# Output halves, quarter stores and all biases on ScalarE in a pairwise field interaction kernel

### What is the reference?

```python
row_idx, col_idx = np.triu_indices(16, k=1)
p = emb_inputs[:, row_idx]          # (2048, 120, 256)
q = emb_inputs[:, col_idx]
out = jnp.einsum('bpe,pef->bpf', p, weight) * q + bias
```

### What does the change do?

- The output buffer keeps its size, but is a ring of 12 halves (128 x 512) instead of 6 tiles. A plain output takes two neighbouring halves; each quarter of a Strassen pair takes one. In a Strassen turn the halves are numbered in the order in which they are written: C11, C22, plain first half of the rows, C12, C21, plain second half.
- Each quarter of a Strassen pair has its own bias instruction and its own 256 KB store. C11 and C22 are biased and stored in their own turn, C12 and C21 in the next one.
- The biases that GpSimd added go to ScalarE, in the turn after; GpSimd has only weights left.

```diff

@@ -19,7 +19,7 @@
 BANK = 512
 TILES = COLS // BANK
 SLOTS = FIELDS - 1
-STAGES = 6
+STAGES = 12
 WARMERS = 20
 HI, LO = 0, 1
 PRODUCTS = ((HI, HI), (HI, LO), (LO, HI))
...
@@ -96,8 +96,8 @@
             turn = Turn(row, k, Unit(plain, blk, i, seconds.pop(0)), s)
             plain += 1
             turn.period = k - leads(row) if s else None
-            turn.tile = tile
-            tile += 4 if s else 2
+            turn.half = half
+            half += 8 if s else 4
             if turns:
                 turn.before = turns[-1]
                 if k > 0:
...
@@ -156,6 +155,39 @@
 def borrows(turn):
     return not periods(turn.row) and turn.plain.n % 2 == 1
+
+
+C11, C22, C12, C21 = 0, 1, 4, 5
+PARTS = {C11: (0, 0), C22: (1, 1), C12: (0, 1), C21: (1, 0)}
+
+
+def plain_half(turn, m):
+    return turn.half + ((2, 6) if turn.strassen else (0, 2))[m]
+
+
+def stores_to(slot):
+
+    starts = [h for t in TURNS for h in [plain_half(t, 0), plain_half(t, 1)] +
+              ([t.half + part for part in PARTS] if t.strassen else [])]
+    return sum(h % STAGES == slot for h in starts)
+
+
+FREED_BY = {}
+
+
+def count_stores():
+    counts, holder = [0] * STAGES, [None] * STAGES
+    for t in TURNS:
+        plain = [(plain_half(t, m), 2) for m in range(CHUNKS)]
+        single = [(t.half + part, 1) for part in PARTS] if t.strassen else []
+        for h, length in sorted(plain + single):
+            FREED_BY[h] = sorted({holder[(h + k) % STAGES] for k in range(length)} - {None})
+            counts[h % STAGES] += 1
+            for k in range(length):
+                holder[(h + k) % STAGES] = (h % STAGES, counts[h % STAGES])
+
+
+count_stores()
 def next_has_t(turn):
@@ -180,7 +212,7 @@
         s_raw = sbuf("s_raw", [P, 3, P], F32)
         w_strassen = sbuf("w_strassen", [P, 2, 7, P], F32R)
         biases = sbuf("biases", [P, PAIRS * CHUNKS], F32)
-        staged = sbuf("staged", [P, STAGES, COLS], F32)
+        staged = sbuf("staged", [P, STAGES, BANK], F32)
         p5 = sbuf("p5", [P, BANK], F32)
         sums = ctx.enter_context(nc.psum_tensor("sums", [P, CHUNKS, COLS], F32))
         parts = ctx.enter_context(nc.psum_tensor("parts", [P, 4, BANK], F32))
...
@@ -256,20 +295,21 @@
                 sp.dma_start(fields[:, slot_of(f)], x_cols[:, f, :, block_cols(0)]).then_inc(slot_landed[slot_of(f)], 16)
             def store_plain(turn, m):
-                u, o = turn.plain, turn.tile + (2 if turn.strassen else 0) + m
-                sp.wait_ge(biased[m], u.n + 1)
-                sp.dma_start(out_cols[:, u.pair, m, block_cols(u.blk)], staged[:, o % STAGES]
-                             ).then_inc(stored[o % STAGES], 16)
+                u, h = turn.plain, plain_half(turn, m) % STAGES
+                sp.wait_ge(biased, CHUNKS * u.n + m + 1)
+                sp.dma_start(out_cols[:, u.pair, m, block_cols(u.blk)], plain_stage(turn, m)).then_inc(stored[h], 16)
+
+            def store_part(turn, part, count):
+                u, h = turn.strassen, (turn.half + part) % STAGES
+                m, t = PARTS[part]
+                sp.wait_ge(s_biased, 4 * u.n + count)
+                sp.dma_start(out_cols[:, u.pair, m, block_tile(u.blk, t)], staged[:, h]).then_inc(stored[h], 16)
             def store_late(turn):
+                if turn.strassen:
+                    store_part(turn, C12, 3)
+                    store_part(turn, C21, 4)
                 store_plain(turn, 1)
-                u = turn.strassen
-                if u:
-                    for m in range(CHUNKS):
-                        o = turn.tile + m
-                        sp.wait_ge(s_biased, CHUNKS * u.n + m + 1)
-                        sp.dma_start(out_cols[:, u.pair, m, block_cols(u.blk)], staged[:, o % STAGES]
-                                     ).then_inc(stored[o % STAGES], 16)
             load_weights(0)
             for t in range(TILES):
@@ -291,10 +331,13 @@
                     load_strassen_weights(s.n + 2)
                 if turn.before:
                     store_late(turn.before)
+                if s:
+                    store_part(turn, C11, 1)
+                    store_part(turn, C22, 2)
                 store_plain(turn, 0)
             store_late(TURNS[-1])
-            for o in range(STAGES):
-                sp.wait_ge(stored[o], 16 * len(range(o, TILE_COUNT, STAGES)))
+            for h in range(STAGES):
+                sp.wait_ge(stored[h], 16 * stores_to(h))
         @block.tensor
         def _(pe):
@@ -447,19 +490,25 @@
                     act.wait_ge(c22_added, s.n)
                 nc.scalar.copy(p5[:], parts[:, C12_BANK]).then_inc(copied, 1)
-            def add_bias(turn):
-                u, o = turn.plain, turn.tile + (2 if turn.strassen else 0)
-                act.wait_ge(multiplied, CHUNKS * u.n + 1)
-                nc.scalar.activation(staged[:, o % STAGES], staged[:, o % STAGES], ACTF.Identity,
-                                     bias=biases[:, CHUNKS * u.pair:CHUNKS * u.pair + 1]).then_inc(biased[0], 1)
-
-            def add_strassen_biases(turn):
-                s = turn.strassen
-                for m in range(CHUNKS):
-                    o, column = turn.tile + m, CHUNKS * s.pair + m
-                    act.wait_ge(s_multiplied, 4 * s.n + 3 + m)
-                    nc.scalar.activation(staged[:, o % STAGES], staged[:, o % STAGES], ACTF.Identity,
-                                         bias=biases[:, column:column + 1]).then_inc(s_biased, 1)
+            def add_bias(turn, m):
+                u, tile_of = turn.plain, plain_stage(turn, m)
+                column = CHUNKS * u.pair + m
+                act.wait_ge(multiplied, CHUNKS * u.n + m + 1)
+                nc.scalar.activation(tile_of, tile_of, ACTF.Identity, bias=biases[:, column:column + 1]
+                                     ).then_inc(biased, 1)
+
+            def add_part_bias(turn, part, count):
+                s, h = turn.strassen, (turn.half + part) % STAGES
+                column = CHUNKS * s.pair + PARTS[part][0]
+                act.wait_ge(s_multiplied, 4 * s.n + count)
+                nc.scalar.activation(staged[:, h], staged[:, h], ACTF.Identity, bias=biases[:, column:column + 1]
+                                     ).then_inc(s_biased, 1)
+
+            def add_late_biases(turn):
+                if turn.strassen:
+                    add_part_bias(turn, C12, 3)
+                    add_part_bias(turn, C21, 4)
+                add_bias(turn, 1)
             def load_field(blk, f):
@@ -502,13 +551,15 @@
                     if u.n > 0 and u.n + 1 < len(PLAIN):
                         round_weights(u.n + 1)
                     load_ahead(turn)
+                    if turn.before:
+                        add_late_biases(turn.before)
                     if rounds_next(turn):
                         round_row(turn.row + 1, 0)
                         round_row(turn.row + 1, 1)
                     if next_has_t(turn):
                         round_t(turn.row + 1, T1)
                         round_t(turn.row + 1, T2)
-                    add_bias(turn)
+                    add_bias(turn, 0)
                     if turn is TURNS[PREPARE]:
                         round_a11(0)
                         round_s123(0)
@@ -520,8 +571,7 @@
                 copy_p1(s)
                 copy_p5(s)
                 load_ahead(turn)
-                if turn.period > 0:
-                    add_strassen_biases(turn.before)
+                add_late_biases(turn.before)
                 if s.n + 1 < len(STRASSEN):
                     round_a11(s.n + 1)
                 if u.n + 1 < len(PLAIN):
@@ -534,11 +584,12 @@
                 if rounds_next(turn):
                     round_row(turn.row + 1, 0)
                     round_row(turn.row + 1, 1)
+                add_part_bias(turn, C11, 1)
+                add_part_bias(turn, C22, 2)
                 if s.n + 1 < len(STRASSEN):
                     round_a12(s.n + 1)
-                add_bias(turn)
-                if turn.last:
-                    add_strassen_biases(turn)
+                add_bias(turn, 0)
+            add_late_biases(TURNS[-1])
         @block.gpsimd
         def _(pool):
@@ -579,16 +630,8 @@
                                         w_strassen[:, HI, S1:S3 + 1].bitcast(F32), ALU.subtract
                                         ).then_inc(s123_lo_ready, 1)
-            def add_bias(turn):
-                u, o = turn.plain, turn.tile + (2 if turn.strassen else 0) + 1
-                column = CHUNKS * u.pair + 1
-                pool.wait_ge(multiplied, CHUNKS * (u.n + 1))
-                nc.gpsimd.tensor_scalar(staged[:, o % STAGES], staged[:, o % STAGES], 1.0,
-                                        biases[:, column:column + 1], ALU.mult, ALU.add).then_inc(biased[1], 1)
-
             low_weights(0)
             low_weights(1)
-            pool.wait_ge(bias_landed, 16)
             for turn in TURNS:
                 u, s = turn.plain, turn.strassen
```

(46 more changed lines are left out.)

### Where does the old version spend its time?

One profiled execution on the slowest core, in us unless ns is written; L12 is line 12 of the kernel. 1 busy time (PEld: TensorE's weight loads), 2 busy tenths in 40 slices (PEclk: granted clock), 3 DMA queues, 4 the chain that ended last, 5 costly groups with the idle time before them and its releaser, 6 DMA issues.

```text
span 1322.0 us, 16763 instructions
## 1 busy us (share of the span) xinstructions
PE 1275.8 (97%) x5498; PEld 1033.2 (78%) x5498; DVE 927.8 (70%) x1093; ACT 763.1 (58%) x1099; POOL 834.1 (63%) x954
## 2 busy tenths in 40 slices
PE   9999999999999999998899999999999999999987
PEld 7788778778877887776678888788887778788766
DVE  5688777768676766674466887777676767676745
ACT  4466656647655665664454666566566555656554
POOL 3566767666666666664544767676776667666753
PEclk9999999999999999998899999999999999999999
DMA  9867778677776677667778777777676767677775
GB/s 312 311 215 283 282 270 296 241 278 265 261 268 245 242 253 280 255 239 259 278 280 309 250 279 281 279 288 290 241 289 243 273 238 271 240 272 259 257 254 207
DMA packets 113430, 351.46 MB, mean 266 GB/s; under 512 B 12096, under 2 KB 12224, under 8 KB 113344
## 3 DMA queue, kind: packets, MB, share of 16 engines
q1 hardware_dynamic: 105184, 318.94, 66.1%
q10 hardware_dynamic: 8160, 31.46, 7.6%
HBM read 98.69 MB, written 251.66 MB: 265 GB/s over the span
## 4 chain that ended last, share of the span: by engine, by line
PE 61%; DMA 15%; DVE 10%; issue 6%; POOL 4%; ACT 3%; SPq 0%; POOLq 0%; DVEq 0%; ACTq 0%
PE sums L317 33%; PE parts L327 24%; DMA out<-staged 14%; DVE staged L655 5%; PE parts L317 4%; POOL staged L586 3%; ACT staged L461 2%; DMA w_raw<-wt 2%; DVE t_raw L638 1%; DVE t_split L620 1%; DVE staged L701 1%; POOL w_strassen L572 1%; DVE staged L704 1%; SPq L261 0%; DVE x_split L614 0%
## 5 line engine op out<-in xcount | busy, mean ns | idle before, releaser
L317 PE MATMUL sums<-x_split,w_plain 128*128 128x512 f32 x3264 | 812.2, 392 | 8.0 <-DVE staged L655 4.5
L317 PEld LDWEIGHTS sums<-x_split,w_plain 128*128 128x128 f32 x3264 | 614.0, 189 | 145.4 <-issue 13.9
L586 POOL TENSOR_SCALAR staged<-staged,biases 128x1024 f32<-128x1024 f32 x146 | 247.0, 1692 | 321.7 <-DVE staged L655 321.7
L655 DVE TENSOR_TENSOR staged<-sums,fields 128x1024 f32<-128x1024 f32 x272 | 331.4, 1220 | 136.4 <-DMA out<-staged 107.5
L327 PE MATMUL parts<-t_split,w_strassen 128*128 128x512 f32 x1128 | 324.3, 396 | 24.4 <-DVE staged L701 20.7
L327 PEld LDWEIGHTS parts<-t_split,w_strassen 128*128 128x128 f32 x1128 | 209.6, 189 | 83.3 <-issue 34.1
L453 ACT ACTIVATE staged<-staged,biases 128x1024 f32<-128x1024 f32 x146 | 168.1, 1152 | 126.0 <-DVE staged L655 120.6
L327 PE MATMUL parts<-x_split,w_strassen 128*128 128x512 f32 x846 | 237.6, 389 | 0.0
L461 ACT ACTIVATE staged<-staged,biases 128x1024 f32<-128x1024 f32 x188 | 205.9, 1146 | 0.0
L547 POOL TENSOR_TENSOR w_plain<-w_raw,w_plain 128x512 fp32r<-128x512 f32 x146 | 190.7, 1306 | 12.3 <-ACT w_plain L390 11.6
L327 PEld LDWEIGHTS parts<-x_split,w_strassen 128*128 128x128 f32 x846 | 158.8, 188 | 33.1
(11 more groups left out here) (27 smaller groups left out, 836.0 us busy)
## 6 DMA issues: line engine op xcount, KB each, us to landing
out<-staged SPq DMA_DIRECT2D x480, 512.0 KB, 4.6
w_raw<-wt SPq DMA_DIRECT2D x146, 256.0 KB, 4.4
fields<-xt ACTq DMA_DIRECT2D x30, 1024.0 KB, 7.6
ws_raw<-wt SPq DMA_DIRECT2D x94, 256.0 KB, 4.5
fields<-xt SPq DMA_DIRECT2D x3, 1024.0 KB, 10.6
fields<-xt SPq DMA_DIRECT2D x2, 512.0 KB, 5.7
biases<-bt SPq DMA_DIRECT2D x1, 120.0 KB, 10.1
```

Source lines behind the costliest of these rows:

```text
L317: mm = pe.matmul(sums[:, m, tile(t)] if own else parts[:, TILES * m + t], w_plain[:, u.n % 2, w, PLAIN_BLOCK[m][c]], x_split[:, turn.row % ...
L586: nc.gpsimd.tensor_scalar(staged[:, o % STAGES], staged[:, o % STAGES], 1.0, biases[:, column:column + 1], ALU.mult, ALU.add).then_inc(bia ...
L655: nc.vector.tensor_tensor(staged[:, o % STAGES], done, fields[:, slot_of(u.j), m], ALU.mult).then_inc(multiplied, 1)
```

### How fast was the old version?

| what | value |
|---|---|
| median of three runs | 1320.98 us (1319.36 to 1328.62) |
| profiled execution | 1323.83 us |
| its span | 1322.0 us |
| TensorE busy (PE) | 1275.8 us (97%), 5498 matmuls |
| VectorE busy (DVE) | 927.8 us (70%) |
| ScalarE busy (ACT) | 763.1 us (58%) |
| GpSimd busy (POOL) | 834.1 us (63%), of it 247.0 us in 146 biases |
| DMA engines busy, mean share | q1 66.1% (weights, stores), q10 7.6% (fields) |
| stores | 480 of 512 KB, 4.6 us from issue to landing in the median |
| chain that ended last | PE 61%, DMA 15%, DVE 10%, issue 6% |

### Did it help?

The kernel now takes 1265.97 us in the median of four runs (1265.1 to 1267.37), where the kernel before took 1322.61 us in the four runs beside it. The span of the profiled execution fell from 1322.0 to 1263.3 us.

A forecast was written before the change was run, and what follows sets the result against it. The prediction took TensorE to bound the kernel, so only its losses elsewhere could be won. Its terms summed as 1321 - 19 - 5 - 2 - 1 + 2 = 1296 us, range 1285 to 1310.

The forecast's parts named there:

- the right mechanism: Strassen turns: VectorE's plain multiply waits for the tile's store from the turn before, and TensorE idles behind VectorE.
- almost a turn: Ring of 12 halves: the plain multiply gets halves of a turn earlier, stored almost a turn before.
- the store waits and the wait behind them: VectorE's 107.5 us of store waits fall below 20 us; 19 of TensorE's 20.7 us C12 wait go.
- The change can only win what TensorE loses elsewhere: TensorE bounds the kernel and never stops in the steady middle; its largest wait elsewhere is 20.7 us.
- TensorE's wait for the C12 multiply: TensorE waits 20.7 us in 13 pieces for VectorE's multiply of the C12 quarter; 19 us go.
- idle time at the end: In the tail, the last Strassen stores go out earlier, which gives about 1 us.
- waits for the low samples, which grew: Rows without Strassen pairs: the late bias stands ahead of rounding the next row's samples, costing 2 us.
- lower clock after stalls: Idle pieces cost clock: 5 us come back in the disturbed stretch (granted clock 0.92), 2 us on the others.
- the engine's own pace: Steady middle: TensorE never stops, and a matmul takes 149.84 / 658 = 228 ns.
- The danger it named: ScalarE, only bias engine, delays weights or samples 1 us in some 30 turns: 1335 us; slower by over 1% 0.05.

### Why the prediction found the right mechanism and under half of the gain

**The main cause.** The kernel was held up because VectorE's plain multiply, about two thirds into a Strassen turn (one with a Strassen pair in it), wrote an output tile whose store had been issued only 4.0 us before (median) and among the last two of its turn. When that store shared the DMA engines with a field load it took up to 9.6 us to land, VectorE stood for up to 5 us, and TensorE ran out of free PSUM banks. The change gives that multiply a pair of halves stored 13.5 us before. The traces have this multiply in 94 turns; its store was late when it landed after VectorE had ended its previous instruction:

| kernel | from the store's issue until VectorE ended its previous instruction, median us | store's landing time, median us (longest) | late |
|---|---|---|---|
| before | 4.0 | 4.8 (9.6) | 69 of 94 |
| before, Strassen stores issued first | 4.6 | 3.9 (8.6) | 12 of 94 |
| after, ring of 8 halves in place of 12 | 7.3 | 3.4 (9.2) | 0 of 94 |
| after | 13.5 | 4.4 (10.3) | 0 of 94 |

The stores that this multiply waits for are hardly faster in the kernel after; they have more time, over a turn of 10.2 us, where the prediction said almost a turn. Two runs show that this is what counts. With the kernel before and only the order of SyncE's late stores changed, so that the two Strassen stores go ahead of the plain one, the time fell from 1322.24 to 1285.47 us. And with the kernel after and the plain bias put back on GpSimd the time was 1267.18 us, so that the relief of GpSimd gives nothing measurable; the kernel before with only that bias moved from GpSimd to ScalarE took 1324.35 us.

**Right: the store waits and the wait behind them.** The prediction said that VectorE's store waits would fall from 107.5 us to below 20 and that 19 of TensorE's 20.7 us of waiting for the C12 multiply would go. Both went to zero.

**Wrong: the loss was taken from one row.** The prediction put the time at 1296 us, 25 us below the kernel before, and the gain was 56.6. The step that failed is "The change can only win what TensorE loses elsewhere", with 20.7 us as the loss, on the ground that in the steady middle TensorE never stops. The span shrank by 58.7 us: 34.6 us of idle time (46.2 to 11.6) and 24.1 us of time that the profile called busy (1275.8 to 1251.7). The sum of the prediction held 25. The terms:

| term | forecast | measured |
|---|---|---|
| TensorE's wait for the C12 multiply | 19 | 20.7 |
| its waits for the plain multiply, low weights, low parts of the sample sums of the Strassen pair, the C12 sum, and issue | not counted | 13.4 |
| idle time at the end | 1 | 2.6 |
| waits for the low samples, which grew | -2 | -3.0 |
| lower clock after stalls | 7 | 9.1 |
| "busy" time beyond that | not counted | 15.0 |

The second row is 4.5 + 2.6 + 1.7 + 1.3 + 3.3 us of the list of waits before. All are gone after. With the plain bias back on GpSimd the wait for low weights came back, with 4.0 us, so that one belongs to GpSimd's relief; of the others only 0.4 us came back. With the stores of the kernel before reordered and nothing else, only 0.3 us of those others was left, so they went with the late stores. About 1 us of the difference in idle time has no row. The last two rows are worked out from the starts of all 5498 matmuls in the two traces. Before, 49 of them ran in the stretches of lower clock and took 9.1 us more than at 226.7 ns each; after, none did before the work had ended.

**Busy was not full.** The last row is the one to learn from. The timeline of the kernel before at 76 to 83 us:

```profile
78.00 1.52 PE L317 MATMUL sums<-x_split,w_plain 128*128 128x512 f32 x6
79.36 0.84 PE L327 MATMUL parts<-x_split,w_strassen 128*128 128x512 f32 x3
80.38 0.93 PE L327 MATMUL parts<-t_split,w_strassen 128*128 128x512 f32 x3 [0.18 <-DVE parts L680]
```

Three matmuls take 0.68 us from start to start in the steady rhythm of this trace, but each matmul is drawn 0.39 us long while the next starts 0.227 us after it, so three cover 0.84 us. From 79.36 to 80.38 is 1.02 us, so TensorE lost 1.02 - 0.68 = 0.34 us, and the idle column says 0.18. Each gap hides 0.16 us, and a gap shorter than that leaves no idle time at all. At full clock the starts in the kernel before have 53 gaps with idle time, which hide 8.6 us, and 92 shorter ones (starts 0.24 to 0.39 us apart) that hide 7.3 us; the kernel after has 3 and 25, with 0.5 and 1.9 us. That is 13.5 of the 15.0 us. Another 2.0 us lie in the remaining starts, 227.2 ns apart in the mean before and 226.8 after, and the first 7 us of the span were 0.6 us slower after. The quiet window bears it out: 850 to 1000 us of the kernel before had 0.16 us of idle time and 658 matmuls, and the kernel after has 663. The prediction divided 149.84 us by 658, got 228 ns and took that for the engine's own pace; the pace is 227 ns, and 1.2 us of that window were lost in gaps that the busy time covers.

The Trainium skill, "Perfetto Trace Analysis", section "Tensor Engine Instruction (MATMUL, LD_WEIGHTS)", says that a matmul's end in a profile is computed from its size and not observed. This trace agrees: 0.39 us are drawn for matmuls that start 0.227 us apart.

**The clock.** The prediction put 7 us on clock that the pauses cost, and the trace has 9.1. The granted clock is 0.91, 0.92 and 0.83 in the three windows of 20 us from 600 to 660 us of the kernel before, where TensorE paused for 2.2 to 3.4 us once per turn, and 1.00 in the same stretch after, where it did not pause. The last of the three windows before:

```profile
640.00:660.00 20.00, 16.60 (x62) 13.17 (x61) 8.77 (x12) 7.06 (x11) 9.91 (x13) 0.83 0.83 288
```

The level before such a fall is 2.4 GHz and the level in it 1.2 GHz; the three matmuls after the pause of 2.82 us that ended at 620.15 took 1.62 us instead of 0.84.

**Right: the price on ScalarE.** The prediction allowed 2 us for late biases that stand ahead of rounding the next row. TensorE's waits for the low samples rose from 1.3 to 4.3 us. The danger it named, ScalarE delaying weights or samples in 30 turns for a time of 1335 us, did not come: ScalarE took on 193 us of work, and TensorE waited three times for low samples.

**What stays open.** The order of issue alone gives 36.8 us, and how the other 20 us divide between halves, early quarters, the ring's order and its depth was not separated. With C11 and C22 biased and stored a turn later the time was 1281.30 us, but a wait for ScalarE's copies of 6.0 us came with it; with 8 halves in place of 12 it was 1277.84 us.

### What carries over to other kernels?

For a ring of buffers, write down for each writer which store it waits for, when that store is issued and what is queued ahead of it; where one has little more time than a store takes, change the order before the depth. Here one moved line in the issuing order was worth 36.8 us, and a ring of 8 halves in the new order (1277.84 us) did better than memory for 12 in the old (1326.36 us). And when the bounding engine is a pipelined one, count its instructions per stretch against the best stretch, instead of adding up its idle column: 440 matmuls against 359 in 100 us told the size of the loss.

### What did the runs show of the hardware that was not expected?

- A 512 KB store took 4.6 us in the median but 9.6 us when it was issued 2.2 us after a 1 MB load. With those loads cut to 32 KB, and the second block's samples left out, the kernel before took 31 us less of 1326, though total waits for stores fell by a quarter only (115.7 to 86.7 us).
- In the kernel after, slow stores cost no wait. Between 580 and 640 us of the kernel after, with four 1 MB loads, stores took 5.7 us (512 KB) and 6.8 us (256 KB) in the median, against 4.1 and 3.5 over the span, and VectorE waited for none.
- Stalls came in a row: the DMA engines of the kernel before went between 0 and 90% busy or more in the rhythm of the turns between 600 and 660 us, and stood nearly still for two slices of 1.5 us when the late store had landed.
- Quarter stores of 256 KB cost the DMA engines little: they landed in 3.5 us against 4.1 for 512 KB, and the busy time of the queue with weights and stores rose by 0.6% for the same bytes (66.1% of 1322.0 us before, 69.6% of 1263.3 us after). No run isolates them.
- Of GpSimd's 146 biases before, 76 ran beside one of VectorE's subtractions that form low samples and took 2.02 us; 48 took 1.12 to 1.14 us, alone or beside a plain multiply only; the rest ran beside VectorE's differences of samples and took 1.49 or 2.54 us. With the bias put back into the kernel after, at the same mean of 1692 ns, the time was 1267.18 us, so none of this shows in it. The Trainium skill, "SBUF — State Buffer", section "SBUF: two separate sides", says that VectorE and GpSimd share a pair of ports that one instruction holds for its whole length. These durations fit that, and no run here isolates it.
